# Two-layer attention on 8 cores: group constants made on GpSimd, weight packs on ScalarE's queue, and a new order on TensorE, VectorE and ScalarE

## The chip, the cores and the metric

The kernel runs on the 8 cores of one Trainium2 chip (two dies of four cores). Every core runs the same program on its own two images of the sixteen, and no core talks to another. The time is that of the slowest core, in microseconds of device time, and the median of the runs is quoted. Engines are named as the profile names them: PE is TensorE's matmul and PEld its weight load, DVE is VectorE, ACT is ScalarE, POOL is GpSimd and SP is SyncE, which here only issues transfers. An engine takes its instructions in order; engines wait for each other through semaphores.

## What is computed

Two residual layers, each a group norm (32 groups of 3 channels) without affine part, followed by attention and a 1x1 convolution. Cut to what matters:

```python
x = x + window_attention(_gn(x), ...)     # layer 0: 12 heads of 8 channels, 4 windows of 8x8
x = x + neighbour_attention(_gn(x), ...)  # layer 1: 8 heads of 16 channels, 3x3 neighbours, zero padded
def _gn(v, G=32, eps=1e-05):              # v: 16 x 96 x 16 x 16
    g = v.reshape(B_, G, C_ // G, H_, W_)
    m = jnp.mean(g, axis=(2, 3, 4), keepdims=True)
    s = jnp.var(g, axis=(2, 3, 4), keepdims=True)
    return ((g - m) / jnp.sqrt(s + eps)).reshape(v.shape)
```

## The kernel before

A core holds both of its images in SBUF with the 96 channels on the partitions and 256 pixels along the row. All matrix products are float32, which is two passes of an instruction pair; the six or so bfloat16 groups are fillers (below) and a constant mask.

**Start.** SP issues the two images, then the weight pack `next_s` (identity, value and output weights of layer 0), then `late_s` (layer 1). ACT's queue issues `spread` (a part of `late_s`), then `member`, a 96 x 3 indicator of a channel's place in its group, read from the identity in HBM by a broadcast, then the pack `early_s` (query and key weights of layer 0). `group_matrix` (PE) multiplies `spread` with itself, and `copy_same` (ACT) writes the result, a 96 x 96 matrix that is 1 where two channels are of one group, into `same`. `stats` (DVE) takes mean and variance of each channel and multiplies them by `member`; `gather_stats` (PE) multiplies with `same`, so that every channel has its group's statistics; `aggregate` (DVE), `inverse_root` (POOL, a power of -0.5) and `normalize0` (DVE, into `xh0`) follow.

**Layer 0**, for each image i: `project_k0`, `project_q0` (PE), `keys0` and `queries0` (copies), `score0` (16 products, 4 chunks of 3 heads), `maxima0` (DVE, one per chunk), `turn_maxima0` (PE), `queries_maxima0` (DVE), `score_turned0` (48 products, keys on the partitions), `exponentials0` (ACT), `weigh0` (PE, three parts), `divide` (DVE), `turn_att0` (PE), `copy_on0` (ACT), `carry0` and `project_out0` (PE, `carry0` adds the image itself).

**Layer 1**, for each image: `stats` to `normalize1` again, `project_k1`, `project_q1`, `project_v1`, `bar` (puts the mask of far pixels into the bank), `score1` in two halves, `less_max1` (DVE: a maximum, then a subtraction), `exponentials1` (ACT), `turn_round1` (PE), `copy_turned1`, `weigh1`, `divide`, `turn_att1`, `project_out1`, `residual` (DVE), and the store of y.

**Order.** There is no scheduler: the calls at the end of each engine's block are its order. The two images are interleaved by hand. `keep_awake` issues n bfloat16 products of constants into a bank that nobody reads, after a wait if one is named; they are the fillers. The first eight begin at once, six stand between the two first `gather_stats`. A matmul waits in order for everything ahead of it on PE, fillers too. Lines of before that the prediction speaks of: L569 is the matmul helper (all products), L410 and L417 are `stats`, L422 `aggregate`, L427 `normalize0`, L448 `keys0`, L468 `maxima0`, L500 the reciprocal of `divide`, L487 and L489 `less_max1`, L239 `inverse_root`, L251 a fill on POOL, L288 `weights0` (lays `early_s` out as `wqk`), L371 the transfer of `member`, L905 the program's own preamble.

Of the kernel before, what the change touches and what calls it, by code (L numbers as in the profile page):

```python
# [6 lines left out]
ALU = mybir.AluOpType  # L7
# [8 lines left out]
GROUPS = 32  # L16
# [51 lines left out]
def program(nc, x, early, next_, late, hot, pen, out):  # L68
    ctx = ExitStack()
    with ctx:  # L70
# [19 lines left out]
        member = sb("member", [C, PER_GROUP])  # L90
        heads3 = sb("heads3", [128, IN0])
# [39 lines left out]
        spread_in, member_in, early_in, next_in, late_in, near_in = (sem(n) for n in ("spread_in", "member_in", "early_in", "next_in", "late_in", "near_in"))  # L131
        same_full, same_done, last_turned, band_done, bias_in, heads_done, wqk_done = (sem(n) for n in ("same_full", "same_done", "last_turned", "band_done", "bias_in", "heads_done", "wqk_done"))
# [103 lines left out]
        def _(pool):  # L236
# [15 lines left out]
            pool.memset(vx0[:, :, :, :, :], 0.0).then_inc(pool_fills, 1)  # L252
            for i in range(MINE):
# [3 lines left out]
            pool.wait_ge(pool_fills, SMALL)  # L257
            inverse_root(0, 0)
            inverse_root(0, 1)
            pool.wait_ge(xhat[0][1], 1)  # L260
# [11 lines left out]
        def _(act):  # L272
# [3 lines left out]

            def copy_same():
                act.wait_ge(same_full, 1)
                act.activation(same[0:C, :, :].rearrange("p g j -> p (g j)"), scores[0:C, 0, 0:C], ACT.Copy).then_inc(same_done, 1)
# [635 lines left out]
```

## Time and profile before

| | us |
|---|---|
| median of 3 runs (48.19 to 48.66) | 48.22 |
| the profiled execution | 48.39 |
| its span, slowest of 8 cores | 46.5 |
| spans of the 8 cores | 44.3 to 46.5 |
| outside the span (48.39 - 46.5) | 1.9 |
| PE busy in the span | 40.7 (87%) |
| DVE busy | 24.4 (52%) |
| ACT busy | 17.4 (37%) |
| POOL busy | 10.9 (23%) |

The span runs from a core's first instruction to its last event. PE's busy time counts the fillers as well, and matmuls overlap each other in the records, so 87% is not a measure of work. A timeline row gives the start in microseconds of the span, the length of the piece, engine, line, operation, what is written and read, and the number of instructions merged into it; a bracket gives the idle time of the engine just before and what ended it. The slowest core is core 0 here; the other cores show which parts of its time are its own.

### The profile page before, as it was taken

The numbers are of one execution on the slowest core, as the hardware profiler recorded it, in microseconds if no ns is written. First come the engines' busy times: TensorE is split into PE (matmuls) and PEld (weight loads), VectorE is DVE, ScalarE is ACT, GpSimd is POOL, SyncE is SP. The second block draws the span as 40 slices with busy tenths as digits, with TensorE's granted clock in tenths as the row PEclk, the third lists the DMA queues.
The fourth block names the chain that finished last, engine by engine and source line by source line (L and its number), as shares of the span: only waits on it lengthen the run. The fifth ranks groups of instructions, "written<-read, shape, count | busy, mean of one in ns | idle before, by whom it ended". The sixth has DMA issues, their size and how long they took to land.

```text
span 46.5 us, 1890 instructions; the slowest of 8 cores (44.3 to 46.5 us)
## 1 busy us (share of the span) xinstructions
PE 40.7 (87%) x809; PEld 27.5 (59%) x809; DVE 24.4 (52%) x65; ACT 17.4 (37%) x40; POOL 10.9 (23%) x38
## 2 busy tenths in 40 slices
PE   3999599987999999999999999999799994898800
PEld 1333325834688957986989454697468873574400
DVE  2950164366883620852033828395814799949510
ACT  0084230002398086003393053209973149532200
POOL 5990040222991000000000493406600000000000
PEclk9999999999999999999999999999999999999999
DMA  0496812222000000000000000000000000000122
GB/s 0 89 152 99 243 40 22 23 25 13 0 0 0 14 0 0 14 0 0 0 14 0 0 7 0 0 14 0 0 0 14 0 0 0 0 14 0 36 63 71
DMA packets 2567, 1.12 MB, mean 24 GB/s; under 512 B 1792, under 2 KB 2560, under 8 KB 2560
## 3 DMA queue, kind: packets, MB, share of 16 engines
q1 hardware_dynamic: 2256, 0.90, 10.4%
q10 hardware_dynamic: 304, 0.11, 1.5%
q8 instruction: 6, 0.10, 0.9%
q14 instruction: 1, 0.01, 0.1%
HBM read 0.82 MB, written 0.20 MB: 22 GB/s over the span
## 4 chain that ended last, share of the span: by engine, by line
PE 65%; DVE 17%; DMA 8%; issue 2%; ACTq 1%
PE turned L569 25%; PE scores L569 24%; PE work L569 12%; DMA member<-in_next 8%; DVE less L489 4%; DVE top L487 4%; DVE kx L448 2%; DVE att L502 2%; DVE vx L473 1%; DVE inv L500 1%; PE turned L748 1%; PE work L777 1%; ACTq L369 1%; PE scores L668 1%; DVE y L510 1%
## 5 line engine op out<-in xcount | busy, mean ns | idle before, releaser
L569 PE MATMUL turned<-const-bfloat16-1.0 128*128 128x512 bf16 x18 | 7.8, 573 | 0.8 <-PEq L905 0.8
L239 POOL TENSOR_TENSOR mv<-mv,power 96x1 f32<-96x1 f32 x4 | 2.2, 547 | 17.8 <-DVE mv L422 17.8
L569 PE MATMUL scores<-kx,q 32*32 32x120 f32 (+1 forms) x192 | 5.5, 289 | 0.5 <-DVE kx L448 0.5
L468 DVE TENSOR_REDUCE top<-scores 128x6 f32<-128x384 f32 x8 | 4.0, 554 | 3.0 <-PE scores L569 3.0
L569 PEld LDWEIGHTS scores<-kx,q 32*32 32x32 f32 (+1 forms) x192 | 3.6, 112 | 1.9 <-ACT q L292 1.0
L569 PEld LDWEIGHTS turned<-const-bfloat16-1.0 128*128 128x128 bf16 x18 | 2.3, 137 | 3.9 <-issue 3.7
L487 DVE TENSOR_REDUCE top<-scores 128x8 f32<-128x480 f32 x4 | 2.6, 655 | 1.8 <-PE scores L569 1.8
L245 POOL COPY halo<-xh 96x60 f32<-96x60 f32 x16 | 2.9, 233 | 2.3 <-DVE xh L435 2.3
L748 PE MATMUL turned<-next_s,p 128*128 128x128 f32 x16 | 2.5, 281 | 0.8 <-ACT p L354 0.7
L354 ACT ACTIVATE p<-less 128x480 f32<-128x480 f32 x4 | 2.4, 599 | 2.2 <-DVE less L489 2.1
L292 ACT ACTIVATE q<-work 128x256 f32<-128x256 f32 x2 | 0.8, 384 | 5.8 <-PE work L569 5.8
L489 DVE TENSOR_TENSOR less<-scores,top 128x480 f32<-128x480 f32 x4 | 2.6, 657 | 0.1
L748 PEld LDWEIGHTS turned<-next_s,p 128*128 128x128 f32 x16 | 1.8, 140 | 1.3 <-issue 0.8
L454 DVE TENSOR_TENSOR kx<-turned,late_s 128x512 f32<-128x512 f32 x2 | 1.4, 693 | 2.0 <-PE turned L569 2.0
L569 PE MATMUL scores<-vx,pt 128*64 128x18 f32 (+1 forms) x80 | 2.4, 207 | 0.0
L349 ACT ACTIVATE vx<-turned 60x512 f32<-60x512 f32 x3 | 1.8, 601 | 1.6 <-PE turned L569 1.5
L358 ACT ACTIVATE pt<-turned 128x512 f32<-128x512 f32 x3 | 1.8, 597 | 1.2 <-PE turned L748 1.1
L569 PE MATMUL turned<-late_s,halo 96*60 96x64 f32 x64 | 2.2, 221 | 0.0
L275 ACT ACT_TABLE_LOAD x1 | 1.3, 1283 | 2.5 <-issue 2.5
L413 DVE BATCH_NORM_STATS2 stat<-work 96x6 f32<-96x256 f32 x2 | 0.8, 424 | 2.6 <-PE work L569 2.6
L569 PEld LDWEIGHTS turned<-late_s,halo 96*60 96x60 f32 x64 | 2.0, 131 | 0.4 <-issue 0.4
L569 PEld LDWEIGHTS scores<-vx,pt 128*64 128x64 f32 (+1 forms) x80 | 2.0, 127 | 0.2
(113 smaller groups left out, 72.8 us busy)
## 6 DMA issues: line engine op xcount, KB each, us to landing
late_s<-in_late SPq DMA_DIRECT2D x1, 241.0 KB, 4.5
xin<-in_x SPq DMA_DIRECT2D x2, 96.0 KB, 2.1
out_dram<-y SPq DMA_DIRECT2D x2, 96.0 KB, 1.7
next_s<-in_next SPq DMA_DIRECT2D x1, 162.0 KB, 3.6
early_s<-in_early ACTq DMA_DIRECT2D x1, 98.0 KB, 3.8
near<-in_hot SPq DMA_DIRECT2D x4, 16.0 KB, 2.2
near<-in_pen SPq DMA_DIRECT2D x4, 7.5 KB, 2.2
late_s<-in_late ACTq DMA_DIRECT2D x1, 12.0 KB, 2.3
```

The costliest lines, as they stand in the source:

```text
L239: pool.tensor_tensor(mv[layer][i][:, 2:3], mv[layer][i][:, 1:2], power[:, :], ALU.pow).then_inc(rstd[layer][i], 1)
L245: ins = pool.tensor_copy(halo[i][:, t, :].rearrange("c (a b) -> c a b", a=KH), xh1[i][:, r:r + KH, c:c + KW])
L275: act.activation(warm[:, :], zero[:, :], ACT.Exp)
L349: act.activation(vx1[i][rows, :, :, at:at + D1].rearrange("p t g d -> p (t g) d"), turned[1][rows, :].rearrange("p (t d) -> p t d", d=D1), ...
L354: act.activation(p1[i][:, two, :, 0:KEYS], less1[i][:, two, :, :], ACT.Exp, scale=SCALE1).then_inc(exp_done[1][i], 1)
L358: act.activation(pt1[i][:, two, :, :].rearrange("p a t -> p (a t)"), turned[two][:, :], ACT.Copy).then_inc(turned_done[1][i], 1)
L454: dve.tensor_tensor(kx1[i][:, :, 1:HW + 1, 1:HW + 1], turned[0][:, 0:PIX].rearrange("c (a b) -> c a b", a=HW).unsqueeze(1).broadcast_to([I ...
L468: dve.tensor_reduce(top0[i][:, :, at:at + 2 * SPOT + 1:SPOT], scores[:, g, 0:2 * HALF0].rearrange("p (a h k) -> p a h k", a=2, h=IN0), AX. ...
L487: dve.tensor_reduce(t, s, AX.X, ALU.max).then_inc(top_done[1][i], 1)
L489: dve.tensor_tensor(less1[i][:, two, :, :].rearrange("p (g u) k -> p g u k", g=2), s, t.rearrange("p (g u) -> p g u", g=2).unsqueeze(3).br ...
L569: return pe.matmul(out_, lhsT, rhs, start=start, stop=stop)
L748: ins = pe.transpose(turned[two][:, (2 * g + grp) * 128:(2 * g + grp + 1) * 128], p1[i][:, two, u:u + IN1, :].rearrange("p h k -> p (h k)" ...
```

## The change

It makes the two group constants in place of loading and multiplying them. POOL fills a 96 x 96 tile `ones_s` and cuts it with three affine selections: `places` (1 where column (j, g) belongs to the channel), `below`, and from that `same`. DVE sums `places` to `member` (`places_sum`). `group_matrix`, `copy_same` and the transfers of `spread` and `member` are gone. ACT's queue now issues `early_s` first and `next_s` second; SP issues the images and `late_s`. The fills of `kx1` and `p1` on POOL move behind the two first `inverse_root`. Six fillers between the first gatherings become four, and one follows the second. On PE the four chunks of `score0(1)` now stand together ahead of `score_turned0(0)`, `score_turned0(1)` moves behind `project_out0(0)`, and layer 1 is rearranged; ACT's and DVE's calls are rearranged to fit.

```diff
@@ SP, ACT: transfers
-            sp.dma_start(packed["next_s"][:, :], next_).then_inc(next_in, 16)
-            act.dma_start(const["spread"][0:GROUPS, :], late[0:GROUPS, columns(LATE)[0]["spread"]]).then_inc(spread_in, 16)
-            ident = columns(NEXT)[0]["ident"].start
-            act.dma_start(member[:, :], next_[0:PER_GROUP, ident:ident + PER_GROUP].unsqueeze(0).broadcast_to([GROUPS, PER_GROUP, PER_GROUP]), allow_slow_non_contiguous=True).then_inc(member_in, 16)
             act.dma_start(packed["early_s"][:, :], early).then_inc(early_in, 16)
+            act.dma_start(packed["next_s"][:, :], next_).then_inc(next_in, 16)
             load_table()
-            copy_same()
             weights0()
             queries0(0)
+            keys0(1)
             queries0(1)
             ones0()
-            keys0(1)
             values0()
@@ POOL, behind the fills of power and zero
+            pool.memset(ones_s[:, :], 1.0).then_inc(ones_done, 1)
+            pool.wait_ge(ones_done, 1)
+            pool.affine_select(places[:, :, :].rearrange("p j g -> p (j g)"), ones_s[:, :], [[-1, PER_GROUP], [-PER_GROUP, GROUPS]], ALU.is_equal, 0.0, base=0, channel_multiplier=1).then_inc(places_done, 1)
+            pool.affine_select(below[:, :, :].rearrange("p g j -> p (g j)"), ones_s[:, :], [[-PER_GROUP, GROUPS], [0, PER_GROUP]], ALU.is_ge, 0.0, base=0, channel_multiplier=1).then_inc(places_done, 1)
+            pool.wait_ge(places_done, 2)
+            pool.affine_select(same[0:C, :, :].rearrange("p g j -> p (g j)"), below[:, :, :].rearrange("p g j -> p (g j)"), [[PER_GROUP, GROUPS], [0, PER_GROUP]], ALU.is_ge, 0.0, base=PER_GROUP - 1, channel_multiplier=-1).then_inc(same_done, 1)
@@ DVE
+            def places_sum():
+                dve.wait_ge(places_done, 1)
+                dve.tensor_reduce(member[:, :], places[:, :, :], AX.X, ALU.add).then_inc(member_done, 1)
@@ PE, start
             keep_awake(8, turned[1])
-            group_matrix()
             gather_stats(0, 0)
-            keep_awake(6, turned[1])
+            keep_awake(4, turned[1])
             gather_stats(0, 1)
+            keep_awake(1, turned[1])
             project_k0(0)
             project_q0(0)
             score0(0, (0, 1, 2, 3), (1, 2))
```

GpSimd's first instructions, before. `L239 ISA` is the build's request that the library with the operation behind it be there; it stands ahead of the first `inverse_root`.

```order
L251 MEMSET top_1 128x256
L252 MEMSET vx 128x864
L254 MEMSET kx_0 128x648
L254 MEMSET kx_1 128x648
L256 MEMSET p_0 128x16x4
L256 MEMSET p_1 128x16x4
L239 ISA
L239 TENSOR_TENSOR mv_0<-mv_0,power 96x1
L239 TENSOR_TENSOR mv_1<-mv_1,power 96x1
```

The same stretch of GpSimd now:

```order
L253 MEMSET ones_s 96x96
L255 ISA
L255 AFFINE_SELECT places<-ones_s 96x96
L256 AFFINE_SELECT below<-ones_s 96x96
L258 AFFINE_SELECT same<-below 96x96
L260 MEMSET top_0 128x256
L260 MEMSET top_1 128x256
L261 MEMSET vx 128x864
L241 TENSOR_TENSOR mv_0<-mv_0,power 96x1
L241 TENSOR_TENSOR mv_1<-mv_1,power 96x1
```

The request now stands ahead of the selections, and these ahead of the larger fills.

TensorE in the middle of layer 0, before, from the turned maxima of image 0 (`top_0`) on; `kx_1,q_1` are the scores of image 1, `qm_0,kx_0` the turned scores of image 0, `vx,pt_0` its `weigh0`, `att_0` its `turn_att0`, `on_0` its `project_out0`.

```order
L569 MATMUL work<-next_s,top_0 128x128 x2
L569 MATMUL scores<-kx_1,q_1 64x192 x8
L569 MATMUL turned<-qm_0,kx_0 64x64 x32
L569 MATMUL work<-qm_0,kx_0 64x64 x16
L569 MATMUL scores<-const-bfloat16-1.0 128x256
L569 MATMUL scores<-const-bfloat16-1.0 128x512 x2
L569 MATMUL scores<-kx_1,q_1 64x192 x8
L569 MATMUL turned<-vx,pt_0 64x18 x24
L569 MATMUL scores<-next_s,top_1 128x128 x2
L569 MATMUL work<-xin,next_s 96x256
L668 MATMUL turned<-next_s,att_0 96x128 x2
L569 MATMUL turned<-const-bfloat16-1.0 128x512
```

And now:

```order
L575 MATMUL scores<-kx_1,q_1 64x192 x16
L575 MATMUL turned<-qm_0,kx_0 64x64 x32
L575 MATMUL work<-qm_0,kx_0 64x64 x16
L575 MATMUL scores<-const-bfloat16-1.0 128x256
L575 MATMUL scores<-next_s,top_1 128x128 x2
L575 MATMUL scores<-const-bfloat16-1.0 128x256
L575 MATMUL turned<-vx,pt_0 64x18 x24
L575 MATMUL scores<-const-bfloat16-1.0 128x512
L575 MATMUL work<-xin,next_s 96x256
L669 MATMUL turned<-next_s,att_0 96x128 x2
L575 MATMUL turned<-const-bfloat16-1.0 128x512
L575 MATMUL work<-on_0,next_s 96x2x8x8 x2
```

Image 1's scores and turned maxima are ahead of image 0's `weigh0`, and `project_out0(0)` comes ahead of image 1's turned scores, which before stood between them.

VectorE at the start of layer 1's scores, before; `mv_1` is `aggregate(1, 1)`, `top_0` and `less_0` are the two steps of `less_max1(0, ...)`, `xh_1` is `normalize1(1)`.

```order
L422 BN_AGGR mv_1<-turned 96x2
L487 TENSOR_REDUCE top_0<-scores 128x8
L489 TENSOR_TENSOR less_0<-scores,top_0 128x480
L435 TENSOR_SCALAR xh_1<-x,mv_1 96x16x16
L487 TENSOR_REDUCE top_0<-scores 128x8
L489 TENSOR_TENSOR less_0<-scores,top_0 128x480
L454 TENSOR_TENSOR kx_1<-turned,late_s 128x2x16x16
```

And now:

```order
L427 BN_AGGR mv_1<-turned 96x2
L492 TENSOR_REDUCE top_0<-scores 128x8
L494 TENSOR_TENSOR less_0<-scores,top_0 128x480
L492 TENSOR_REDUCE top_0<-scores 128x8
L494 TENSOR_TENSOR less_0<-scores,top_0 128x480
L440 TENSOR_SCALAR xh_1<-x,mv_1 96x16x16
L459 TENSOR_TENSOR kx_1<-turned,late_s 128x2x16x16
```

`normalize1(1)` moved behind both halves of image 0. On PE, `gather_stats(1, 1)`, for which `mv_1` waits, moved from ahead of `score1(0, 0)` to behind it.

## Rows read from the trace of the kernel before

**Rows 1.** Spans and granted clock of the cores.

```profile
core 0: 46.5 us, clock 1.000
...
core 3: 44.3 us, clock 1.000
```

**Rows 2.** Chain of waits of core 0: start, length, what.

```profile
1.20 3.88 DMA member<-in_next
```

**Rows 3.** Timeline of core 0, first 12 us.

```profile
0.78 3.57 PE L569 MATMUL turned<-const-bfloat16-1.0 128*128 128x512 bf16 x8 [0.78 <-PEq L905]
...
2.90 0.42 DVE L410 BATCH_NORM_STATS2 stat<-xin 96x6 f32<-96x256 f32 x1 [0.32 <-DMA xin<-in_x]
...
4.28 0.63 PE L569 MATMUL scores<-late_s 32*96 32x96 f32 x2
...
5.42 0.48 PE L569 MATMUL scores<-spaced,same 97*96 97x18 f32 x2 [0.51 <-DVE spaced L417]
...
5.74 0.46 ACT L288 ACTIVATE wqk<-early_s 97x96 f32<-97x96 f32 x2 [0.54 <-DMA early_s<-in_early]
5.74 2.73 PE L569 MATMUL turned<-const-bfloat16-1.0 128*128 128x512 bf16 x6
...
6.91 0.60 DVE L427 TENSOR_SCALAR xh<-xin,mv 96x128 f32<-96x128 f32 x2 [0.17 <-POOL mv L239]
...
8.25 0.40 PE L569 MATMUL scores<-spaced,same 97*96 97x18 f32 x2
...
8.49 1.20 PE L569 MATMUL turned<-xh,wqk 97*128 97x256 f32 x2
...
10.80 0.91 PE L569 MATMUL scores<-kx,q 32*64 32x192 f32 x32 [0.47 <-DVE kx L448]
...
11.83 1.95 DVE L468 TENSOR_REDUCE top<-scores 128x6 f32<-128x384 f32 x4 [0.57 <-PE scores L569]
```

**Rows 4.** Timeline of core 3, the same steps.

```profile
5.05 1.47 PE L569 MATMUL turned<-const-bfloat16-1.0 128*128 128x512 bf16 x6
...
6.96 0.70 PE L569 MATMUL turned<-xh,wqk 97*128 97x256 f32 x2 [0.33 <-ACT wqk L288]
...
8.56 0.91 PE L569 MATMUL scores<-kx,q 32*64 32x192 f32 x32 [0.47 <-ACT q L292]
```

**Rows 5.** Core 0 by stretch: length, PE busy (instructions), granted clock, DMA share, GB/s.

```profile
6.50:8.40 1.90, 1.90 (x7) 1.00 0.18 17
```

**Rows 6.** Timeline of core 0, GpSimd.

```profile
0.80 0.56 POOL L251 MEMSET top<- 128x256 f32 x2
...
6.33 0.55 POOL L239 TENSOR_TENSOR mv<-mv,power 96x1 f32<-96x1 f32 x1 [2.88 <-DVE mv L422]
```

**Rows 7.** Timeline of core 0, from the turned maxima to layer 1's first scores.

```profile
14.54 0.89 PE L569 MATMUL scores<-kx,q 32*64 32x192 f32 x16
...
15.14 1.20 PE L569 MATMUL turned<-qm,kx 32*64 32x64 f32 x63
...
15.52 1.02 DVE L468 TENSOR_REDUCE top<-scores 128x6 f32<-128x384 f32 x2 [0.45 <-PE scores L569]
...
18.58 1.58 PE L569 MATMUL turned<-vx,pt 128*64 128x18 f32 x48
...
20.20 0.31 DVE L500 RECIPROCAL inv<-turned 128x24 f32<-128x24 f32 x1 [0.62 <-PE turned L569]
...
21.60 1.63 PE L569 MATMUL scores<-qm,kx 32*64 32x64 f32 x96
...
25.77 0.31 DVE L500 RECIPROCAL inv<-scores 128x24 f32<-128x24 f32 x1 [0.35 <-PE scores L569]
...
27.57 0.65 PE L569 MATMUL work<-on,next_s 97*96 97x128 f32 x4
...
29.32 0.65 PE L569 MATMUL scores<-kx,q 32*32 32x120 f32 x32
...
30.07 0.66 DVE L487 TENSOR_REDUCE top<-scores 128x8 f32<-128x480 f32 x1 [0.41 <-PE scores L569]
```

More of the change, by code:

```diff
@@ L90, in program @@
         member = sb("member", [C, PER_GROUP])
+        ones_s = sb("ones_s", [C, PER_GROUP * GROUPS])
+        places = sb("places", [C, PER_GROUP, GROUPS])
+        below = sb("below", [C, GROUPS, PER_GROUP])
         heads3 = sb("heads3", [128, IN0])
@@ L129, in program @@
         work = [works[:, n, :] for n in range(2)]
-        spread_in, member_in, early_in, next_in, late_in, near_in = (sem(n) for n in ("spread_in", "member_in", "early_in", "next_in", "late_in", "near_in"))
-        same_full, same_done, last_turned, band_done, bias_in, heads_done, wqk_done = (sem(n) for n in ("same_full", "same_done", "last_turned", "band_done", "bias_in", "heads_done", "wqk_done"))
+        early_in, next_in, late_in, near_in = (sem(n) for n in ("early_in", "next_in", "late_in", "near_in"))
+        ones_done, places_done, same_done, member_done, last_turned, band_done, bias_in, heads_done, wqk_done = (sem(n) for n in ("ones_done", "places_done", "same_done", "member_done", "last_turned", "band_done", "bias_in", "heads_done", "wqk_done"))
         x_in = [sem(f"x_in_{i}") for i in range(MINE)]
@@ L252, in _ @@
             pool.memset(vx0[:, :, :, :, :], 0.0).then_inc(pool_fills, 1)
+            pool.wait_ge(pool_fills, SMALL)
+            inverse_root(0, 0)
+            inverse_root(0, 1)
+            pool.wait_ge(xhat[0][1], 1)
             for i in range(MINE):
@@ L392, in _ @@
             copy_turned1(0, 0)
+            exponentials1(0, 1)
             queries1(1)
-            exponentials1(0, 1)
             copy_turned1(0, 1)
+            ones1(1)
+            exponentials1(1, 0)
             values1(1)
-            exponentials1(1, 0)
             exponentials1(1, 1)
@@ L524, in _ @@
             dve.memset(on[0][1][C:C + 1, :], 1.0).then_inc(dve_fills, 1)
+            places_sum()
             stats(0, 0)
@@ L576, in keep_awake @@
                     mm(into[:, 0:wide], nc.const_aps.tensor(1.0, (128, 128), BF16), nc.const_aps.tensor(1.0, (128, wide), BF16))
-            def group_matrix():
-                pe.wait_ge(spread_in, 16)
-                mm(scores[0:C, 0, 0:C], const["spread"][0:GROUPS, :], const["spread"][0:GROUPS, :]).then_inc(same_full, 1)
             def gather_stats(layer, i):
@@ L798, in _ @@
             score0(1, (1,), (IN0, IN0))
+            score0(1, (2,), (IN0, IN0))
+            score0(1, (3,), (IN0, IN0))
             score_turned0(0)
             keep_awake(1, scores[:, 1, :], 256, (top_done[0][1], 2))
-            keep_awake(2, scores[:, 1, :], done=(top_done[0][1], 2))
-            score0(1, (2,), (IN0, IN0))
-            score0(1, (3,), (IN0, IN0))
+            turn_maxima0(1)
+            keep_awake(1, scores[:, 1, :], 256, (top_done[0][1], 2))
             weigh0(0, 0)
@@ L806, in _ @@
             weigh0(0, 2)
-            turn_maxima0(1)
+            keep_awake(1, scores[:, 1, :], done=(top_done[0][1], 2))
             carry0(0)
@@ L810, in _ @@
             keep_awake(1, turned[0], done=(att_done[0][0], 1))
+            project_out0(0)
+            keep_awake(1, turned[0], done=(att_done[0][0], 1))
             score_turned0(1)
-            project_out0(0)
+            carry0(1)
+            gather_stats(1, 0)
             weigh0(1, 0)
             weigh0(1, 1)
-            gather_stats(1, 0)
             weigh0(1, 2)
-            carry0(1)
             keep_awake(1, turned[0], done=(att_done[0][0], 1))
+            project_k1(0)
             turn_att0(1)
-            project_k1(0)
+            project_q1(0)
             project_out0(1)
-            project_q1(0)
-            keep_awake(1, turned[0], done=(k_done[1][0], 1))
             bar(0, 0)
+            bar(0, 1)
+            score1(0, 0)
             gather_stats(1, 1)
-            score1(0, 0)
+            score1(0, 1)
             keep_awake(1, turned[0], done=(k_done[1][0], 1))
             project_v1(0)
-            bar(0, 1)
-            score1(0, 1)
+            turn_round1(0, 0)
+            bar(1, 1)
             project_q1(1)
-            turn_round1(0, 0)
+            project_k1(1)
             bar(1, 0)
-            bar(1, 1)
-            project_k1(1)
-            weigh1(0, 0)
             turn_round1(0, 1)
             score1(1, 0)
+            weigh1(0, 0)
             score1(1, 1)
             project_v1(1)
+            turn_round1(1, 0)
             weigh1(0, 1)
-            turn_round1(1, 0)
             turn_round1(1, 1)
+            weigh1(1, 0)
             turn_att1(0)
-            weigh1(1, 0)
             weigh1(1, 1, (0,))
```

18 lines of the change are left out of this document (5 added, 13 removed).

## The prediction

> **What bounds the kernel now.** The first view is the cores' spans: the slowest core has 46.5 us and core 3, with the same program, 44.3 [rows 1]. So 2.2 us of the time belong to the slow core alone, and the reader should look for the place where the two part. The second view is the chain that ended last. It begins with 3.88 us of waiting for the transfer of `member`, and soon has a little later it holds the six fillers, 2.73 us in the timeline [rows 2, 3]: the start hangs on a constant, and then on products that nobody needs. The timeline of the start says how. Image 0's statistics are taken at 2.90 to 3.32, yet the first gathering runs at 5.42, since `member` had not landed; x-hat is finished at 6.91 + 0.60 = 7.51, and the keys' projection that needs it starts at 8.49, behind the six fillers and the second gathering [rows 3].
>
> The two cores part here. Core 0's six fillers take 2.73 us and one begins every 0.42; core 3's take 1.47, one every 0.21 or so. Its key projection takes 0.70 where core 0's takes 1.20 [rows 3, 4]. The granted clock is 1.00 on both cores and in the stretch itself [rows 1, 5], so that column doesn't tell them apart, but the durations do: 512 columns in 0.42 us are 1.2 GHz and in 0.21 us 2.4 GHz. What PE did before is the same eight fillers, from 0.78 on, on both; on core 0 it was then idle or in small products from 4.28 to 5.74 without rising. From the start of the key projection to the first score product core 0 needs 10.80 - 8.49 = 2.31 us and core 3 8.56 - 6.96 = 1.60. At the first score product they stand 2.24 apart, which is the whole difference of the spans: behind it both cores do the same in the same time. That product is therefore the milestone for the first half of the sum.
>
> **The start, step by step.** The eight first fillers stay; the next product on PE could begin at 4.28, where `group_matrix` began [rows 3]. Now that is the first gathering. It needs `spaced`, and so `member`, statistics and `same`. Statistics end at 3.32; the multiplication and its hand-overs take until about 3.7 (0.4). The three selections have no row. From below, one is not shorter than a fill of as many columns, 0.28 us for 256 [rows 6], so about 0.1; from above, I allow twice the slowest operation of POOL on one column, 0.55 for the power [rows 6], so 1.1. I take 0.3, near the fill, since they touch 96 columns. `same` is then there at 0.9 + 3 x 0.3 + hand-overs = 2.0, at the upper end at 4.3. Even that costs nothing, the cover being the eight fillers until 4.2. DVE's sum of 96 columns (under the 0.42 of the statistics) lies in DVE's wait for the image.
>
> From the first gathering at 4.28: the next filler came 0.32 behind it (5.74 - 5.42), four take 4 x 0.42, so the second gathering is at 6.28; the step behind it came 0.24 later (8.49 - 8.25), one filler takes 0.42, and the key projection starts at 6.94. On DVE's side x-hat ended 7.51 - 5.42 = 2.09 behind the first gathering, so at 6.37: PE is the later by 0.5. `wqk` waited for `early_s` until 5.74 [rows 3] and on core 3 is what the projection waited for [rows 4]; its transfer is now the first on its queue, and it drops out. The fifth and last filler still costs up to 0.4 on the path.
>
> Then comes the pace. With core 3's 1.60 the first score product is at 8.54, with core 0's 2.31 at 9.25, against 10.80: a gain of 2.26 or of 1.55. I take the first. PE now has no longer gap than about 0.3 between 0.78 and 8 us, where core 0 had over a microsecond of idling and small products ahead of its second fillers. The Trainium skill, "TensorE: Matmul & The Clock Gate", Part 1, says that the half-rate clock is the default and that activity releases it, at a point that varies from run to run; the two cores agree with that, the granted clock of 1.00 does not.
>
> What can spoil it is the landing of image 0. Its transfer shared the engines with 12 KB, now with the 98 KB of `early_s`. Bounds: nothing, or as late as `early_s` was, 5.74 instead of 2.90, which would give the gathering at 5.74 + 0.42 + 0.4 = 6.6. There are 0.6 us of slack ahead of 4.28, and I take the delay as covered. The Trainium skill, "DMA: Bandwidth & Descriptors", section Issuing engines are not separate DMA queues, has all issuers' transfers interleave on the same 16 engines; by that rule the image is later than before, and the sum is the same as long as it is by less than 0.6. The second image is read right behind the first `aggregate`, at about 5.0, and has the 0.5 by which PE is the later as its slack.
>
> **The new order, in four legs.** Durations are those of core 0 behind the milestone.
> - From the last maximum of image 0 (11.83 + 1.95 = 13.78) to its `divide` at 20.20 [rows 3, 7]: 6.42. Now: 0.76 for turning the maxima (to 14.54), then 0.98 from image 1's first chunk to its first maximum (14.54 to 15.52; PE needs 0.60 for two chunks, 14.54 to 15.14, so 1.20 for four), four maxima 1.95, 0.15 to the turn of those, 0.67 for it and a short filler, 1.63 for the 48 products (18.58 to 20.20). That is 6.14: **-0.3**. The turned scores, 1.62, hide behind the maxima.
> - From there to image 1's `divide` at 25.77: 5.57 [rows 7]. Now image 0 has to be projected first: 1.80 from `divide` to the projection (as 25.77 to 27.57), 0.76 for it and a filler, 1.56 for the 96 turned scores, 0.7 for `carry0` and the gathering, 1.63 for `weigh0(1)`: 6.45, **+0.9**.
> - From there to the first score of layer 1 at 29.32: 3.55. Now keys and queries of image 0 stand inside the wait for the other image's output, and 1.80 + 0.48 + two bars 0.44 = 2.72 are left: **-0.8**.
> - From there to the first maximum of layer 1: 0.75 [rows 7]. Now the gathering of image 1 stands behind the 32 products (0.59) and `aggregate` ahead of the maximum on DVE (0.4 + 0.2): 1.2, **+0.45**. `exponentials1`, `copy_turned1` and `project_k1(1)` are queued behind it, so it stays on the path. Behind it the steps follow each other as before; `weigh1` parts change places inside waits, at 0.
>
> Sum of the order: +0.25, which with the -2.26 is -2.0. On the profiled execution: 48.39 - 2.0 = 46.4. The median is 0.17 lower than that execution, so I predict **46.2**.
>
> **Rivals.**
> - *The pace stays low past the projections* on at least one core. The gain at the milestone is then 1.55: 48.22 - 1.55 + 0.25 = **46.9**. For it: five of eight cores rose late before, as their spans show by the two in [rows 1]. Against it: PE's closer work. Chance 0.14.
> - *The order is worth more than my legs say*, since leg 2 and leg 4 were added up as if nothing overlapped, and if both are at 0 the sum is 48.22 - 2.26 - 1.1 = **44.9**; half of that is 45.5. Chance 0.12.
> - *The image lands late*: the gathering slips from 4.28 towards the 6.6 of the upper bound, and the same microseconds come back; at 2.0 nothing is left, **48.2**. The slack of 0.6 speaks against it. Chance of within 1% of before: 0.07.
> - *The selections start late, and it is slower.* The library's request stands ahead of the first selection. Before, it stood in POOL's wait of 2.88 us ahead of the power, which then started at once when its input came [rows 6]; so it took less than 2.8 there, and no cost shows. Taken at that bound, `same` is there at 0.9 + 2.8 + 1.1 = 4.8, a loss of 0.5. It decides from 4.3 on (the first gathering would be at 6.3); at twice the bound, 5.6, the gathering is at 7.6 and the time **49.5**. The Trainium skill, "GPSIMD Engine Reference", 2.1 Instruction dispatch, has the first call to a freshly loaded kernel pay an IRAM load of about 6 us; by that page the estimate is about 50 us. The rows bear it out only if the library was not resident, and they bound it at under half. Chance 0.06.
>
> **How the numbers follow.** Forecast as worked out 0.61; its own range is 45.8 to 46.7, from the pace (0.7 up) and the legs. Low pace 0.14, better order 0.12, no gain 0.07, slower 0.06. The range of 45.2 to 47.4 takes in the first three and part of the late landing, and leaves out the last and the far end of the better order. A change of 1% is about what this kernel's measurement can tell from none. Faster by over 1% (below 47.7) 0.87, within 1% 0.07, slower 0.06.
>
> **What would show it.** In the new profile: the first gathering at 4.2 to 4.5 on the slowest core with nothing ahead of it but fillers; `same` finished before 4.2, and no idle stretch of POOL over 1 us in front of the selections; the key projection at 6.5 to 7.1, taking 0.7; the first score product at 8.4 to 8.8; spans of the cores within 0.6 us of each other, where they were 2.2 apart. For the legs: `divide` of image 0 at 17.6 +- 0.4, of image 1 at 24.1, the first layer-1 score at 26.9 and its maximum 1.2 later. The prediction is wrong if the first maximum of image 1 isn't on DVE right behind `qm`, if projections still take 1.2 us on the slowest core, or if the image's statistics start after 3.6.

## The result and the profile after

| | before | after |
|---|---|---|
| median | 48.44 us | 49.59 us |
| runs | 48.66, 48.22, 48.19, 49.49 | 49.73, 51.78, 49.46, 49.28 |
| profiled execution | 48.39 us | 49.73 us |
| its spans by core | 44.3 to 46.5 us | 44.5 to 47.8 us |

Before has one run more here than in the table ahead of the prediction, 49.49. The kernel is slower: the ratio of after to before is 1.024, with a 95% interval of 1.015 to 1.034, which leaves open whether it is by more than 2%. Forecast was 46.2. An execution counts as slow when one die is over 1% longer than the other at a lower granted clock, or when it is over 1.5% above the fastest of its kernel; a ratio is made of fast executions alone, and where a kernel has fewer than two of these (e4, e8, e11 and e12 below) only the median of all is given. The spans say at once where to look:

```profile
core 0: 44.5 us, clock 1.000
core 1: 47.8 us, clock 0.929
core 2: 45.0 us, clock 1.000
core 3: 45.4 us, clock 1.000
core 4: 45.5 us, clock 1.000
core 5: 44.9 us, clock 0.982
core 6: 44.8 us, clock 1.000
core 7: 45.1 us, clock 0.993
```

Seven cores are at 44.5 to 45.5, where five cores of before had 45.9 to 46.5. One is at 47.8 with a lower granted clock, and the time is that of the slowest. The other three executions have the same mark, not always on another core: cores 3 and 6 (46.9 and 47.6 us at 0.927 and 0.928), core 6 (47.4 at 0.928), and core 4 (47.3 at 0.928). In the last of these, 51.78 us, core 7 has 49.9 at a clock of 1.000, which is another thing (last section).

**The start did what it should.** Timeline of core 0, its first 9 us, against [rows 3]:

```profile
1.12 0.28 POOL L255 TENSOR_SCALAR_AFFINE_SELECT places<-ones_s 96x96 f32<-96x96 f32 x1
1.36 0.54 POOL L256 TENSOR_SCALAR_AFFINE_SELECT below<-ones_s 96x96 f32<-96x96 f32 x1
1.97 0.54 POOL L258 TENSOR_SCALAR_AFFINE_SELECT same<-below 96x96 f32<-96x96 f32 x1
3.33 0.42 DVE L415 BATCH_NORM_STATS2 stat<-xin 96x6 f32<-96x256 f32 x1 [0.40 <-DMA xin<-in_x]
4.21 0.44 PE L575 MATMUL scores<-spaced,same 97*96 97x18 f32 x2
5.64 0.32 PE L575 MATMUL scores<-spaced,same 97*96 97x18 f32 x2
6.43 0.67 PE L575 MATMUL turned<-xh,wqk 97*128 97x256 f32 x2 [0.25 <-DVE xh L432]
8.00 0.91 PE L575 MATMUL scores<-kx,q 32*64 32x192 f32 x32 [0.47 <-ACT q L297]
```

The selections follow the fill of `ones_s` at once and end at 2.51. The image's statistics slipped from 2.90 to 3.33, inside the slack of 0.6. The first gathering is at 4.21, the key projection at 6.43 and takes 0.67, and the first score product is at 8.00 (10.80 before). On the eight cores it is between 8.0 and 8.6.

**The middle did not.** Timeline of core 1, TensorE, against [rows 7]:

```profile
11.97 1.39 PE L575 MATMUL scores<-kx,q 32*64 32x192 f32 x32
13.13 1.17 PE L575 MATMUL turned<-qm,kx 32*64 32x64 f32 x64
14.09 0.56 PE L575 MATMUL work<-qm,kx 32*64 32x64 f32 x24
15.91 0.34 PE L575 MATMUL work<-qm,kx 32*64 32x64 f32 x8 [1.26 <-issue]
16.95 1.99 PE L575 MATMUL turned<-vx,pt 128*64 128x18 f32 x48
19.28 1.06 PE L575 MATMUL work<-xin,next_s 96*96 96x256 f32 x2
21.33 1.14 PE L575 MATMUL work<-on,next_s 97*96 97x128 f32 x4
22.83 2.47 PE L575 MATMUL scores<-qm,kx 32*64 32x64 f32 x96
```

Two things are to be seen. Among image 0's turned scores, in front of the last 8 of 96, PE stands 1.26 us with no semaphore behind it ("issue"). All eight cores have that gap at that product, 0.71 to 1.26 us long; before had no gap over 0.3 us there. And from 18 us on the durations are half as long again or more: the four products of the projection take 1.14 (0.65 on core 0), the 96 turned scores 2.47 (1.63 on core 0). Core 1 by stretch (length, PE, weight load, DVE, ACT and POOL busy, granted clock, DMA share, GB/s):

```profile
14.00:16.00 2.00, 0.74 (x49) 0.60 (x43) 0.91 (x2) 1.09 (x2) 0.00 (x0) 1.00 0.00 0
16.00:18.00 2.00, 2.00 (x48) 1.72 (x50) 0.00 (x0) 0.60 (x1) 0.00 (x0) 0.98 0.03 8
18.00:20.00 2.00, 2.00 (x23) 1.54 (x20) 0.98 (x3) 0.00 (x0) 0.00 (x0) 0.50 0.00 0
22.00:24.00 2.00, 2.00 (x48) 1.38 (x50) 0.60 (x2) 0.00 (x0) 0.00 (x0) 0.50 0.00 0
24.00:26.00 2.00, 2.00 (x70) 1.80 (x64) 0.00 (x0) 1.12 (x3) 0.00 (x0) 0.82 0.03 8
```

The clock is 1.2 GHz from 17.9 to 24.7, after a stretch in which PE was busy 0.74 of 2 us and one in which it was busy throughout. What that costs is read from DVE's first operation of image 1's `divide`, here on core 1 and then on core 0, which had stood only 0.71 us:

```profile
27.56 0.31 DVE L505 RECIPROCAL inv<-scores 128x24 f32<-128x24 f32 x1 [0.15 <-PE scores L575]
24.30 0.31 DVE L505 RECIPROCAL inv<-scores 128x24 f32<-128x24 f32 x1 [0.15 <-PE scores L575]
```

The two were already 1.18 apart at image 0's `divide` (18.99 against 17.81). So 2.1 us come in between, in the slow stretch.

In the stretch of the gap the trace has one instruction transfer. DMA of core 1 between 13.5 and 14.6:

```profile
DMA packets 1, 0.02 MB, mean 15 GB/s; under 512 B 0, under 2 KB 0, under 8 KB 0
q8 instruction: 1, 0.02, 5.1%
```

It began at 13.60 and PE went on 2.31 us later. On the eight cores that distance is 2.2 to 2.8. In before a transfer of that size begins at 15.23 on core 0 and PE has its next instructions in time.

### The profile page after: what moved, and what is told of

The parts are those of the page before. It is cut to its first block, busy times and chain, and to the rows that moved or that the text cites. A ratio compares the mean times of both kernels' runs of the same rounds, so it can differ in the third digit from the quotient of the medians.

```text
span 47.8 us, 1887 instructions; the slowest of 8 cores (44.5 to 47.8 us)
## 1 busy us (share of the span) xinstructions
PE 40.2 (84%) x806; PEld 27.2 (57%) x806; DVE 24.4 (51%) x66; ACT 17.4 (36%) x39; POOL 12.3 (26%) x42
## 4 chain that ended last, share of the span: by engine, by line
PE 55%; DVE 18%; issue 7%; DMA 6%; ACT 6%; POOL 1%; DVEq 0%; POOLq 0%
PE scores L575 21%; PE turned L575 16%; PE work L575 14%; DMA xin<-in_x 6%; DVE less L494 4%; DVE top L492 4%; ACT vx L354 2%; DVE att L507 2%; DVE vx L478 1%; DVE kx L459 1%; DVE inv L505 1%; PE turned L749 1%; DVE xh L432 1%; ACT pt L363 1%; ACT p L359 1%
## 5 line engine op out<-in xcount | busy, mean ns | idle before, releaser
L575 PE MATMUL turned<-const-bfloat16-1.0 128*128 128x512 bf16 x17 | 7.0, 525 | 0.8 <-PEq L907 0.8
L575 PE MATMUL scores<-kx,q 32*32 32x120 f32 (+1 forms) x192 | 4.9, 289 | 0.6 <-ACT q L297 0.5
L575 PEld LDWEIGHTS scores<-qm,kx 32*64 32x64 f32 x96 | 2.3, 198 | 0.6 <-issue 0.6
L575 PE MATMUL scores<-qm,kx 32*64 32x64 f32 x96 | 2.5, 284 | 0.0
L330 ACT ACTIVATE pt<-scores 128x512 f32<-128x512 f32 x2 | 1.1, 594 | 3.7 <-PE scores L575 3.7
```

Of the source, the lines that this page charges most:

```text
L330: act.activation(pt0[i][:, 2 * n:2 * n + 2, :].rearrange("p a t -> p (a t)"), turned_bank(i, n), ACT.Exp, scale=SCALE0).then_inc(exp_done[ ...
L575: return pe.matmul(out_, lhsT, rhs, start=start, stop=stop)
```

## Experiments

All are made of before and after; a core "falls" where its mean granted clock is under 0.965, and is "undisturbed" at 0.98 or more, unless its clock rose late (last section). Ratios are to before, timed on the same chip; there were four chips (e1 to e4, e5 to e8, e9 to e12, e13 and e14), on which before has 48.23 to 48.37. Before is not free of falls: of these 40 executions of it 11 have one, nine of them with 0.954 at the lowest and times up to 48.83, two with 0.864 and 0.865 (52.19 and 52.54 us).

**The two halves apart.** e1 has the new start, and before's order from image 0's first scores on, on TensorE, ScalarE and DVE (its first lines against after):

```
             score0(0, (0, 1, 2, 3), (1, 2))
+            project_q0(1)
             project_k0(1)
             project_v0()
-            project_q0(1)
             turn_maxima0(0)
...
```

> The changed start (constants made on POOL, both packs on ScalarE's queue, fillers 8, 4, 1, the later fills of POOL behind x-hat) with the order of before on PE, ScalarE and DVE from image 0's first scores on. Theory A (the start gains about 2.2 us on every core, and the loss comes from the new order in the middle, where PE is so thinly used between 14 and 18 us that one core's granted clock falls to half for some 7 us): no core falls, all spans 44.3 to 45.2, time 46.2 to 46.8. Rival B (the new start itself, its later landings or the later fills on POOL, brings the slow core): a core of 47 or more remains, time 49 to 50. Rival C (the new order is longer by its own legs, on all cores): also 46.2 to 46.8 here; it is the next kernel that tells C from A.

**46.54 us, ratio 0.966 (0.960 to 0.972).** Spans of undisturbed cores are 43.8 to 44.8. There is no gap over 0.3 us between 8.7 and 30 us. One core of 40 falls, core 1 of the profiled execution, with 0.953 and 46.0: its clock is halved from 17.8 to 21.2, though PE had neither the gap nor a thin stretch ahead of it:

```profile
14.00:16.00 2.00, 1.91 (x19) 1.10 (x16) 0.17 (x1) 1.20 (x4) 0.00 (x0) 1.00 0.00 0
16.00:18.00 2.00, 2.00 (x53) 1.86 (x51) 1.11 (x3) 0.00 (x0) 0.00 (x0) 0.94 0.03 8
```

Rival B is out, since no core has 47 or more.

e2 is the reverse: before's start, the new order.

> The start of before with the new order from image 0's first scores on. Theory A: most cores as in before (44.4 to 46.7, the order being worth within 0.3), but one or two cores with a mean granted clock near 0.93 and a span 2.5 to 3 us above that, time 49.5 to 51.5. Rival B: no core at 0.93, time 48.2 to 48.7. Rival C: every core longer by about as much, time 49.5 to 51 with spans 2 apart as in before and clocks at 1.0.

**50.17 us, ratio 1.043 (1.038 to 1.049).** A core at 0.929 or 0.930 in each of the four executions, with 48.2 to 48.5, the others at 45.1 to 47.5. The order alone costs 1.9 us and the start alone gains 1.7; put together they do not cancel, as after is 1.2 above before.

**Filling the thin place.** e3 is after with more fillers behind the gap:

```
             keep_awake(1, scores[:, 1, :], 256, (top_done[0][1], 2))
+            keep_awake(2, scores[:, 1, :], done=(top_done[0][1], 2))
             turn_maxima0(1)
-            keep_awake(1, scores[:, 1, :], 256, (top_done[0][1], 2))
+            keep_awake(2, scores[:, 1, :], done=(top_done[0][1], 2))
```

> The changed kernel with two fillers of 512 columns added ahead of the turn of image 1's maxima, and the filler of 256 behind it replaced by two of 512: about 1100 more columns between 15 and 17 us on PE. Theory A: no core's clock falls, the fillers cost 0.3 to 0.8 us on the path, spans 44.8 to 45.6, time 46.7 to 47.4. Rivals B and C: the fillers only cost, time 49.8 to 50.4. Rival D (the stall of PE for its next instructions, 0.6 to 1.3 us in the turned scores, is the loss by itself): stays at 49.5 to 50.2.

**48.29 us, ratio 1.000 (0.996 to 1.004).** In ten executions no core is below 0.984. The gap stays (0.7 to 1.3 us). The fillers are on the path: undisturbed spans average 45.8 where after has 44.9, which is more than was forecast, and the time missed its 46.7 to 47.4. Yet it is 1.3 under that of after: useless products take the fall away.

e5 puts two fillers ahead of the gap, where they should cost nothing:

```
+            keep_awake(2, turned[1], done=(k_done[0][1], IN0))
             score_turned0(0)
```

> The changed kernel with two fillers of 512 columns ahead of image 0's turned scores. In the traces so far PE comes to product 213 or so (record 426 of PE) and stands until 2.2 to 2.8 us after an instruction transfer of 16 KB began. Theory A (the stall is such a transfer, of fixed length; the thin work of PE around it brings the clock down): the fillers take the place of 0.42 us of the stall, which shrinks from about 0.95 to 0.5 us; undisturbed cores keep their spans of 44.5 to 45.2, cores at a mean clock of 0.93 become rare or go, time 46.8 to 47.6. Rival D (the stall is a dependency, not a transfer): it keeps its length, spans grow by 0.4. Rival E (the clock falls by the chip's state, not by what PE does): a core at 0.93 in each run as before, time 49.5 to 50.

**47.60 us, ratio 0.982 (0.975 to 0.989).** The gap is 0.3 to 0.55, and PE goes on 2.4 to 2.8 us after the transfer began, as before the edit. Undisturbed spans are 44.3 to 45.7, on average 45.1 against 44.9 in after, and no core is below 0.984. So the end of the gap hardly moves, and work put ahead of it costs 0.2 or so.

e6 moves the place of the transfer in the program: the first eight fillers of 512 columns become 32 of 128.

> The changed kernel with its first eight fillers of 512 columns written as 32 of 128: the same columns, 24 more products ahead of everything. Theory A (stall tied to a place in PE's instruction stream): PE stands at the same record 426, which is now 24 products earlier in the program, right between the two parts of the turned scores, and the stall is 0.3 to 0.6 us shorter; time 48 to 49.6, fewer cores at 0.93. Rival D (dependency): the stall stays in front of the last 8 products of the turned scores, 48 records later in the count.

**49.08 us, ratio 1.006 (1.000 to 1.012).** The gap at 14 to 16 us was expected to shrink and is gone: the transfer begins at 10.3 to 11.1, so its end is covered. The next gap of that kind keeps its count, though: PE's long gap at 36 us stands before record 1417 or 1420 of PE, as in e1 (1416 or 1419), although 48 records were put in. Now it falls among the value products and is 0.88 to 1.43 long, and on three of the eight cores a fall of 3.4 us follows there (two to five cores fall in each of ten executions, mostly at 0.945 to 0.963). In e1 it is 0.75 to 1.29 long and no fall follows before 42.7 us, so a gap alone does not bring one. Core 0 of e6:

```profile
36.90 0.44 PE L575 MATMUL turned<-late_s,halo 96*60 96x64 f32 x6 [1.43 <-issue]
...
36.00:38.00 2.00, 1.10 (x25) 0.86 (x29) 0.88 (x2) 0.62 (x2) 0.00 (x0) 1.00 0.00 0
38.00:40.00 2.00, 1.72 (x66) 1.30 (x62) 1.07 (x4) 0.94 (x2) 0.00 (x0) 0.67 0.04 8
40.00:42.00 2.00, 2.00 (x56) 1.38 (x46) 0.99 (x4) 0.38 (x1) 0.00 (x0) 0.50 0.00 0
```

**Which edit of the order.** e4 takes image 1's chunks 2 and 3 and the turn of its maxima back behind the turned scores:

```
             score0(1, (1,), (IN0, IN0))
-            score0(1, (2,), (IN0, IN0))
-            score0(1, (3,), (IN0, IN0))
             score_turned0(0)
             keep_awake(1, scores[:, 1, :], 256, (top_done[0][1], 2))
-            turn_maxima0(1)
-            keep_awake(1, scores[:, 1, :], 256, (top_done[0][1], 2))
+            keep_awake(2, scores[:, 1, :], done=(top_done[0][1], 2))
+            score0(1, (2,), (IN0, IN0))
+            score0(1, (3,), (IN0, IN0))
...
-            keep_awake(1, scores[:, 1, :], done=(top_done[0][1], 2))
+            turn_maxima0(1)
             carry0(0)
```

> The changed kernel with one piece of the order taken back: image 1's score chunks 2 and 3, the two fillers of 512 and the turn of image 1's maxima stand behind the turned scores and the 48 products as before. Theory A with the stall exposed by the 32 score products put ahead: the stall of 0.6 to 1.3 us inside the turned scores goes or lies under DVE's maxima, no core's clock falls, time 46.2 to 47.0. If the rest of the new order (both turned scores, projection ahead) brings the fall: a core at 0.93 remains, time 49 to 50. Rival C: about 49.6.

**52.03 us, three to five cores falling in each of six executions.** A miss: this makes it worse, and the gap (0.3 to 0.9) now stands inside chunk 2. Before beside it has 12 of 13 executions at 48.57 or less, so this is the kernel and not the chip. e7 does that piece alone, put onto e1 (the lines above with the signs exchanged):

> The kernel with the new start alone (e1), and of the new order only the piece in front of image 0's carry: image 1's four score chunks ahead of image 0's turned scores, the turn of image 1's maxima ahead of the 48 products, fillers of 256, 256 and 512 columns. Theory A: the stall of about 0.9 us inside the turned scores is back on every core, and one core or more falls to a mean clock of 0.93 in most executions, time 48.8 to 50. Rival F (it is the later part of the order, image 1's turned scores behind image 0's projection and the layer 1 pieces, that costs): no fall, 46.2 to 46.8.

**46.92 us, ratio 0.968 (0.959 to 0.977).** The gap is back on all cores (0.56 to 1.14), and undisturbed spans stay at 43.8 to 45.3. One core of 32 falls, to 0.952 and 45.5. Undisturbed spans average 44.4 where e1 has 44.3, and the two ratios lie inside each other's intervals: the gap by itself costs little, and my theory's first form is refuted.

e8 is e1 with the third piece, image 1's queries:

```
             score0(0, (0, 1, 2, 3), (1, 2))
-            project_q0(1)
             project_k0(1)
             project_v0()
+            project_q0(1)
...
             queries0(0)
+            keys0(1)
             queries0(1)
             ones0()
-            keys0(1)
```

> The kernel with the new start alone (e1), with image 1's query projection behind its key and value projections and its key copies ahead of its query copy on ScalarE. e4 differed from e1 in this and in the later order, and its instruction transfer began 0.8 to 1.2 us later, so that PE stood 0.4 to 0.9 us. If this edit moves the transfer (theory A, first form): it begins at 13.7 to 14 instead of 12.4 to 12.9, PE stands inside chunk 2 of image 1's scores, cores at 0.93, time 49 to 51. If it does not (second form, the later order moved it): no stall, 46.3 to 46.9.

**51.24 us, four to seven falls in each of seven executions**, where before beside it has 12 of 13 at 48.83 or less. Timelines of TensorE, core 5, first e1, then e8:

```profile
12.29 1.20 PE L575 MATMUL turned<-qm,kx 32*64 32x64 f32 x63
13.92 0.72 PE L575 MATMUL scores<-const-bfloat16-1.0 128*128 128x256 bf16 x3
14.56 1.51 PE L575 MATMUL scores<-kx,q 32*64 32x192 f32 x16
16.00 1.58 PE L575 MATMUL turned<-vx,pt 128*64 128x18 f32 x48
```

```profile
12.86 1.16 PE L575 MATMUL turned<-qm,kx 32*64 32x64 f32 x64 [0.20 <-issue]
14.42 0.72 PE L575 MATMUL scores<-const-bfloat16-1.0 128*128 128x256 bf16 x3
15.07 0.70 PE L575 MATMUL scores<-kx,q 32*64 32x192 f32 x5
16.60 1.00 PE L575 MATMUL scores<-kx,q 32*64 32x192 f32 x11 [0.83 <-issue]
17.53 1.69 PE L575 MATMUL turned<-vx,pt 128*64 128x18 f32 x48
```

ScalarE's last copy of the values ends at 12.76 instead of 12.11, since the query copy now waits for a projection behind the 32 value products. The turned scores wait for `v0_done`: 0.57 us later. The transfer begins at 13.80 instead of 12.41, and the gap is in front of DVE's maxima of chunk 2. Why it begins 1.4 us later where PE is 0.6 later stays open. Nor does the size of the gap tell which core falls: cores 3 and 4 fall with 0.28 and 0.29, core 0 does not with 0.56.

**Four corners.** e9 is after with the queries put back (the diff above, signs exchanged). So it has the chunks ahead and the later order; e7 has the first alone, e10 the second alone, e1 neither.

> The changed kernel with one edit taken back: image 1's query projection ahead of its key and value projections, and its query copy ahead of the key copies on ScalarE, as before. e8 has shown this edit alone to cost 4.7 us, e7 the chunks ahead to cost 0.2 to 0.4. Theory G (the edit puts ScalarE's copy of the values 0.65 us later, so the turned scores 0.5 us later, and with the transfer of instructions PE is left thin at 14 to 18 us, where the clock falls): undisturbed cores 44.0 to 44.8, falls rare, time 46.5 to 47.2. Rival H (the changed kernel's loss comes from its later order together with the chunks ahead): a core at 0.93 stays in each execution, 49.3 to 49.9.

> The new start with the order of before up to image 0's carry, and the new order behind it (image 0 projected ahead of image 1's turned scores, layer 1 pieces moved on PE, ScalarE and DVE). Theory G: as e1, 46.2 to 47.0, no falls; what differs from e1 is the net of my legs from the first output on, between -0.3 and +0.6. Rival H: falls, 48 to 50.

| | before's later order | new later order |
|---|---|---|
| chunks behind, no gap | e1 46.54, 0.966 | e10 48.27 (46.83, 47.14, 49.39, 49.99), 0.975 (0.966 to 0.983) |
| chunks ahead, gap | e7 46.92, 0.968 | e9 **49.04**, 1.014 (1.005 to 1.022) |

The chunks alone (e7) cost 0.4 us at most. The later order alone (e10) costs 0.3 and 0.6 in two executions; 49.39, the profiled one, has a core that rose late (last section), and 49.99 has a core at 0.929. So the later order alone can bring a fall too, in one of four. Together they cost 2.5, and in e9 a core at 0.927 to 0.930 is in each of the four executions, while its undisturbed cores have 44.0 to 45.5. That is rival H, though 49.04 lies under its 49.3, and theory G is refuted. The edit that costs 4.7 us on e1 (e8) costs only some 0.5 on e9, which it makes into after; why is open. The difference between e7 and e9 by stretch: core 3 of e7, then core 1 of e9.

```profile
17.00:18.00 1.00, 1.00 (x23) 0.91 (x20) 0.20 (x1) 0.00 (x0) 0.00 (x0) 0.64 0.08 16
20.00:21.00 1.00, 1.00 (x49) 1.00 (x52) 0.00 (x0) 0.00 (x0) 0.00 (x0) 0.65 0.00 0
21.00:22.00 1.00, 1.00 (x65) 0.93 (x54) 0.00 (x0) 0.50 (x2) 0.00 (x0) 1.00 0.06 16
```

```profile
17.00:18.00 1.00, 1.00 (x24) 0.82 (x21) 0.31 (x1) 0.00 (x0) 0.00 (x0) 0.73 0.08 16
20.00:21.00 1.00, 1.00 (x5) 0.86 (x5) 0.00 (x0) 0.00 (x0) 0.00 (x0) 0.50 0.00 0
23.00:24.00 1.00, 1.00 (x49) 1.00 (x44) 0.00 (x0) 0.46 (x1) 0.00 (x0) 0.50 0.07 16
```

Both fall between 17 and 18. In e7 the 96 turned scores of image 1 are next and the clock is back between 20 and 21; in e9 PE has 5 products in 20 to 21, for image 0 is projected first, and the clock is back only at 24.3. That the order sets the length does not hold throughout: e8 has its turned scores as early as e7, and three of its six falls last 6.8 us, not 3.4 as the expectation of e13 says.

e11 and e12 try the remedies on e8: two more fillers ahead of chunk 2 (`keep_awake(4, ...)` for `keep_awake(2, ...)`), and the 32 narrow first fillers.

> e8 (queries behind, 51.2 us, up to five cores falling) with four fillers of 512 columns instead of two between the turned scores and image 1's score chunk 2. The two more need 0.43 us and stand where PE otherwise stops 0.6 to 1.1 us for its instructions, now 4 records later. Theory G: the place is filled, undisturbed cores keep their 45.4 or gain nothing, falls become fewer, 47.5 to 49.5. If the falls do not depend on how PE is filled there: 51 to 52, as many cores at 0.93.

> e8 with its first eight fillers of 512 columns written as 32 of 128, which in e6 moved the place of the instruction transfer 24 products forward and took the stall at 14 to 16 us away. Theory G in the form that the stall is what brings the fall: no stall over 0.3 us before 30 us, no fall at 17 to 20 us, undisturbed cores at about 44.8, the fall late at 38 us seen in e6 on some cores, time 47.3 to 48.8. If it is the lateness of the values alone: falls at 17 to 20 us stay, 50 to 51.5.

**e11: 50.76 us**, one to five falls in an execution where e8 had four to seven, undisturbed cores 44.6 to 46.1. The gap is 0.26 to 0.54 on six cores and gone on two; one core falls at 19 us with 0.53 and one with 0.26. The time lies between the two forecasts, and the claim is only half borne out. **e12: 50.67 us over four executions (52.62, 53.06, 47.50, 48.73).** No gap in the middle, and in the profiled execution no fall at 17 to 20: seven cores at 44.3 to 45.4 where e8 had 45.4 to 49.1. The eighth has 50.3 with a clock of 1.000; it rose at 20.0 (last section). e12 changes the gap and also when everything behind it runs, so it speaks for the gap as the cause of the fall without showing it; its time is no gain.

**One cause at a time out of after.** e13 puts image 1's turned scores ahead of image 0's projection again, and nothing else:

```
             keep_awake(1, turned[0], done=(att_done[0][0], 1))
+            score_turned0(1)
             project_out0(0)
             keep_awake(1, turned[0], done=(att_done[0][0], 1))
-            score_turned0(1)
             carry0(1)
```

> The changed kernel with image 1's turned scores put back ahead of image 0's projection (image 0's attention turned, filler, turned scores, projection, filler). Profiled so far, falls of the clock at 17 to 19 us last 3.4 us on a core where the 96 turned scores follow soon (e7, e8), and 6.8 us where fillers and projection stand first (after, e9). Theory K (the stall sets off the fall, and the thin stretch of the later order at 18 to 21.5 us decides that it lasts 6.8 us): falls remain on single cores but last 3.4 us, mean clock 0.95 to 0.96 instead of 0.93, slowest span 45.9 to 46.6, time 47.5 to 48.4. Rival L (the length has nothing to do with this order): 6.8 us, mean clock 0.93, time 49.3 to 49.9.

**47.45 us (46.87 to 49.58), ratio 0.975 (0.965 to 0.985).** With the gap of 0.7 to 1.0 on seven cores, no core is at 0.93 any more; one execution has two, at 0.953 and 0.957. This is near theory K's forecast, except that falls became rare where they were expected to stay and be short. e14 is e9 with e5's two fillers:

> e9 (the changed kernel with image 1's queries back ahead, 49.0 us) with the two fillers of 512 columns of e5 ahead of image 0's turned scores, in place of 0.42 us of the stall. Theory K: the stall shrinks to 0.1 to 0.6 us, no core falls to 0.93, undisturbed cores keep 44.0 to 44.8, time 46.5 to 47.0: 0.5 under e5 and 2.0 to 2.5 under e9. Rival (e5 was better than after by chance or by the state of the chip): 48.5 to 49.1 as e9, with cores at 0.93.

**46.71 us, ratio 0.967 (0.960 to 0.973).** 49.04 becomes 46.71 by two fillers. Core 1 (TensorE timeline):

```profile
13.21 0.61 PE L575 MATMUL turned<-const-bfloat16-1.0 128*128 128x512 bf16 x2
13.75 1.16 PE L575 MATMUL turned<-qm,kx 32*64 32x64 f32 x64
14.73 0.52 PE L575 MATMUL work<-qm,kx 32*64 32x64 f32 x22
15.42 0.44 PE L575 MATMUL work<-qm,kx 32*64 32x64 f32 x10 [0.17 <-issue]
```

All spans of four executions are 43.8 to 45.0 and no core is below 0.982. e14 and e1 are the best versions and equal within their intervals: a clear gain over both kernels.

Over all runs, a core at 0.931 or lower is in every execution of after, e2, e4, e8 and e9 (25 of 25), in 6 of the 18 of e6, e10 and e11, in none of the 35 of e1, e3, e5, e7, e12, e13 and e14, and in 2 of the 40 of before.

## Why the prediction was wrong

- **What bounds the kernel, and the start: right in kind, too large in size.** The gathering was forecast at 4.28 and measured at 4.21; the key projection at 6.94, and 6.43, so the order of who is late was the other way: x-hat, not PE, ended that wait; the first score at 8.54, and 8.0 to 8.6. The selections took 0.28 and 0.54, not 0.3, and `same` was there at 2.51, not 2.0, all covered. The gain of the start was put at 2.26 for the slowest core, which by itself would give 48.22 - 2.26 = 46.0; e1 measures 1.7, and 46.54, since the slowest of eight early cores is still up to 0.5 behind the best of before (44.8 against 44.3 in [rows 1]).
- **The legs: three right, one wrong and hidden by luck.** On core 0 `divide` of image 0 was forecast at 17.6 and is at 17.81, that of image 1 at 24.1, and 24.30; the first layer 1 score at 26.9, and 26.89; its maximum 1.2 later, and 1.21. But the first of these agrees only because two misses cancel: the first score product came 0.54 earlier than forecast, and leg 1 was longer. From image 0's last maximum (9.04 + 1.95 = 10.99) to its `divide` it took 6.82 and not 6.14, about the gap of 0.71 more. Other cores stood up to 0.5 longer, and undisturbed spans average 44.9 where e1 has 44.3. Taking the queries back (e9) gives about half of that, 44.6.
- **The step that failed** is "behind it both cores do the same in the same time", taken as true for a new order: every duration behind the first score product came from core 0 at 2.4 GHz [rows 7]. I priced what each product costs and never asked what the order leaves PE to do between them. With "the turned scores, 1.62, hide behind the maxima" I put 128 small products one behind the other, with no filler or wait in between; PE stopped 1.05 to 1.63 us after an instruction transfer had begun and went on 2.2 to 2.8 us after it had. Leg 2 put 1.8 + 0.76 us of waiting and one short projection in front of the 96 products that had filled that place. They were counted as -0.3 and +0.9. What the runs show in place of that: together they bring one or two cores of eight to 1.2 GHz for 6.8 us in every execution (after, e9), such a core ends 2.0 to 2.9 us behind the median of the eight (4.1 in one execution of e9), and that core is the time. Each was cheap or mostly so without the other (e7, e10), and fillers take the loss away (e3, e14).
- **The spans within 0.6 of each other**, my own mark for a right start, would have shown it: seven are within 1.0, the eighth 2.3 above.
- **The rivals:** of the four, none was this. "The pace stays low" had the right quantity, but at the start. The selections' lateness did not occur; POOL went from fill to selection in 0.1 us, with no load in between.

The traces have single instruction packets of 16 KB, and gaps that keep to a count of PE's records (425 to 427 in after, e2 to e5 and e7 to e9; 1416 to 1420 in e1 and e6). The Trainium skill, "Advanced Engine Details and Errata", section ISA Cache, has instructions come in lines of 16 KB, 256 instructions each. The size of the packets agrees; the 256 no run here shows. The Trainium skill, "TensorE: Matmul & The Clock Gate", section A second HAM failure mode: psum-queue depth-cycling, tells of PE idling briefly between groups of products often enough that the clock goes back and forth. Core 1 agrees in part: 0.74 us of work in 2 and then a clock of 0.50, but one stretch and one fall, and e1's fall came without any such idling.

Shown is that the new order brings the falls, that neither of its two pieces does so alone in most executions, and that fillers take them away. What is argued and not shown is how: that the gap sets a fall off. There are falls without it (e1 core 1) and many gaps without a fall (seven of eight cores in after), and no run moved the transfer alone without adding records. Nor is it mere chance which core falls. All 18 falls at 17 to 20 us in the kept traces began 13.6 to 13.7 us after that core's own clock had first risen (on core 1 of after at 4.25 and 17.91). So when a core rises, which differs from execution to execution, goes with whether and where it falls; why, these runs do not say.

## What to carry to other kernels

When an order is changed around an engine whose clock follows its work, ask of each stretch what that engine still does in it, and not only when each step ends: take the thinnest place of the new order, and look whether a neighbouring edit has made it longer. Two edits, one that costs 0.4 us at most (e7) and one that costs 0.3 to 0.6 in half of its executions (e10), cost 2.5 together, so they must be timed as a pair. And where a long run of small products made this engine wait for its own instructions, two fillers ahead of the wait cost nearly nothing and were worth 2.3 us (e9 against e14).

## What the hardware showed that I had not expected

- **Instructions as a resource.** PE went on 2.2 to 3.0 us after a 16 KB instruction transfer began, in all kernels where it had to wait. In after it began when PE was at record 250 or so (314 on core 1), and from there to the first missing one (426) PE needs 1.5 to 1.6 us (1.05 on core 1).
- **Half rate costs small products as much as large ones.** The two products of 256 columns that carry x over take 1.06 instead of 0.60 and the projection's four 1.14 instead of 0.65. The 48 products of 18 columns take 1.99 instead of 1.58, but only the later part of them ran in the fall: there one begins every 53 ns, where on core 0 it is every 29.
- **A rise that fails.** In e12, core 6 stayed at half rate until 20.0 us and ended at 50.3 (the others at 44.3 to 45.4), while the spans' view gives it a clock of 1.000:

```profile
core 5: 44.7 us, clock 1.000
core 6: 50.3 us, clock 1.000
```

Core 1 of e10 rose at 13.5 (47.5 us) and core 4 of e5 at 20.1 (50.2). The new start doesn't rule it out, and by its span of 49.9 at a clock of 1.000 core 7 of after's slowest execution is such a core too. In before's profile five of eight cores rose late, at 9.6 to 10.2 us. The column reads 1.000 because it has no record ahead of the rise; durations of the fillers (0.42 or 0.21 us apart) tell.
